# First attention: the causal mask of the maxima pass, moved from TensorE products into VectorE's maximum

### What does this kernel compute?

```python
q = (x @ Wq.T).reshape(N, L, H, D).transpose(0, 2, 1, 3)     # N 4, L 1024, H 16, D 16; k, v alike
q = _layernorm(q, gq, bq)
k = _layernorm(k, gk, bk)
scores = jnp.einsum('nhld,nhmd->nhlm', q, k) * SM_SCALE
causal = jnp.tril(jnp.ones((L, L), dtype=bool))
scores = jnp.where(causal, scores, NEG)                      # NEG = -1e30
attn = jax.nn.softmax(scores, axis=-1)
out = jnp.einsum('nhlm,nhmd->nhld', attn, v)
```

### What does the change do?

GpSimd sets up a constant `edge` of 128 x 512 at the start: zeros, and in its last 128 columns the mask (0 where the key is not after the query, -1e30 elsewhere). In a tile that ends on the diagonal VectorE takes the maximum with one instruction that adds the last n columns of `edge` to the scores, writes the sum over the scores in PSUM and puts the maximum of the sum into `mxp`. The other tiles keep the plain reduction. TensorE's two mask products of those tiles, with their weight loads, are gone. The mask of the transposed scores (L697) stays.

```diff
+        edge = sb("edge", [P, CHUNK])
...
                 set_constants(pool, c)
+                pool.memset(edge[:], 0.0)
+                pool.drain()
+                pool.affine_select(out=edge[:, CHUNK - P:], in_=edge[:, CHUNK - P:], compare_op=ALU.is_ge, fill=-1e30,
+                                   base=0, pattern=[[-1, P]], channel_multiplier=1)
...
                         for h in range(2):
-                            v.tensor_reduce(mxp[:, t, 2 * e + h, i:i + 1], dslot(step, h)[:, 0:n], AX_X, ALU.max
-                                            ).then_inc(s_dve, 1)
+                            got = dslot(step, h)[:, 0:n]
+                            peak = mxp[:, t, 2 * e + h, i:i + 1]
+                            if i * CHUNK + n == (t + 1) * P:
+                                v.tensor_tensor_reduce(got, got, edge[:, CHUNK - n:], 1.0, LOWEST, ALU.add, ALU.max,
+                                                       peak).then_inc(s_dve, 1)
+                            else:
+                                v.tensor_reduce(peak, got, AX_X, ALU.max).then_inc(s_dve, 1)
...
-                        edge = hi == (t + 1) * P
                         for h in range(2):
                             at = slice(KC * h, KC * h + KC)
                             last = pe.matmul(dslot(step, h)[:, 0:hi - lo], qT[at, u % 3, e, t * P:(t + 1) * P],
-                                             kT[at, u % 3, e, lo:hi], start=True, stop=not edge)
-                        if edge:
-                            for h in range(2):
-                                last = pe.matmul(dslot(step, h)[:, hi - lo - P:hi - lo], c["identb"][:], c["mask_q"][:],
-                                                 start=False, stop=True)
+                                             kT[at, u % 3, e, lo:hi], start=True, stop=True)
                         last.then_inc(s_deep, 2)
```

### Where does the old version spend its time?

One profiled execution on the slowest core, in us unless ns is written; L12 is line 12 of the kernel. 1 busy time (PEld: TensorE's weight loads), 2 busy tenths in 40 slices (PEclk: granted clock), 3 DMA queues, 4 the chain that ended last, 5 costly groups with the idle time before them and its releaser, 6 DMA issues. The chain is left out here.

```text
span 4156.2 us, 55566 instructions
## 1 busy us (share of the span) xinstructions
PE 3557.9 (86%) x21924; PEld 2566.7 (62%) x21924; DVE 2526.1 (61%) x3838; ACT 2219.6 (53%) x2873; POOL 994.3 (24%) x922
## 2 busy tenths in 40 slices
PE   4788888887999999996767777777775999999998
PEld 3445444445888889996323333333322888889998
DVE  4555555553443345554999999999897443335564
ACT  2454545554332234442888898899886332224443
POOL 3321223210002201113463262362320002210121
PEclk7999999998999999998787878888777999999999
DMA  3000000001001103432000000000001001012332
GB/s 116 1 1 1 1 1 1 1 1 61 6 20 37 33 33 111 105 87 73 1 1 1 1 1 1 1 1 1 1 1 61 6 6 40 28 47 79 95 90 54
DMA packets 86804, 124.91 MB, mean 30 GB/s; under 512 B 7767, under 2 KB 73257, under 8 KB 86544
## 3 DMA queue, kind: packets, MB, share of 16 engines
q1 hardware_dynamic: 68880, 100.18, 7.1%
q0 software_dynamic: 17664, 21.17, 3.1%
HBM read 85.15 MB, written 42.55 MB: 31 GB/s over the span
## 5 line engine op out<-in xcount | busy, mean ns | idle before, releaser
L487 DVE TENSOR_REDUCE a_mxp<-a_deep 128x1 f32<-128x512 f32 (+3 forms) x768 | 392.0, 552 | 348.4 <-PE a_deep L667 289.5
L1817 DVE TENSOR_TENSOR b_w<-b_w 128x2048 f32<-128x2048 f32 x256 | 582.5, 2307 | 22.9 <-ACT b_w L1895 14.7
L1854 ACT ACTIVATE b_w<-b_ring 128x1024 f32<-128x1024 f32 x512 | 480.7, 1053 | 85.5 <-PE b_ring L1937 85.0
L1925 PE MATMUL b_acc<-b_w,b_vg 128*32 128x512 f32 x2048 | 348.0, 762 | 157.3 <-DVE b_w L1817 157.2
L1895 ACT ACTIVATE b_w<-b_w 128x2048 f32<-128x2048 f32 x256 | 468.0, 1898 | 1.4
L1367 ACT ACTIVATE f1hid<-f1ring 128x512 f32<-128x512 f32 (+2 forms) x256 | 132.6, 518 | 577.6 <-PE f1ring L1447 560.6
L1367 ACT ACTIVATE f2hid<-f2ring 128x512 f32<-128x512 f32 (+2 forms) x256 | 132.6, 518 | 576.7 <-PE f2ring L1447 559.4
L586 ACT ACTIVATE a_prob<-a_wide 128x1024 f32<-128x1024 f32 (+1 forms) x320 | 294.1, 943 | 235.9 <-PE a_wide L697 162.2
L1285 DVE TENSOR_TENSOR f1hid<-f1hid,f1ring 128x512 f32<-128x512 f32 (+2 forms) x256 | 150.2, 587 | 440.2 <-ACT f1hid L1367 440.1
L1285 DVE TENSOR_TENSOR f2hid<-f2hid,f2ring 128x512 f32<-128x512 f32 (+2 forms) x256 | 150.2, 587 | 439.5 <-ACT f2hid L1367 439.4
L1937 PE MATMUL b_ring<-b_qT,b_kT 64*128 64x512 f32 x1024 | 258.6, 552 | 132.8 <-ACT b_w L1854 96.5
(11 more groups left out here) (340 smaller groups left out, 6940.1 us busy)
## 6 DMA issues: line engine op xcount, KB each, us to landing
X<-expert_in SPq DMA_DIRECT2D x16, 650.0 KB, 5.0
expert_in<-a_zeros SPq DMA_DIRECT2D x8, 650.0 KB, 10.8
X<-in_x SPq DMA_DIRECT2D x4, 1024.0 KB, 10.3
x_mid<-X SPq DMA_DIRECT2D x8, 512.0 KB, 3.2
f1raw_x<-in_rd SPq DMA_DIRECT2D x4, 1024.0 KB
f1raw_xf<-in_rg SPq DMA_DIRECT2D x4, 1024.0 KB, 4.9
f1raw_xf<-in_ru SPq DMA_DIRECT2D x4, 1024.0 KB, 7.0
f1raw_g<-in_rg SPq DMA_DIRECT2D x4, 1024.0 KB, 4.8
```

Source lines behind the costliest of these rows:

```text
L487: v.tensor_reduce(mxp[:, t, 2 * e + h, i:i + 1], dslot(step, h)[:, 0:n], AX_X, ALU.max).then_inc(s_dve, 1)
L1817: v.tensor_tensor(one(m), one(m), one(m), ALU.mult).then_inc(s_wts, 1)
L1854: s.activation(w[:, m, 2 * pair:2 * pair + 2, :].rearrange("p h n -> p (h n)"), slot(at + pair), ACT.Ln, scale=SHEP_EPS ** -2).then_inc(R. ...
L1925: last = pe.matmul(acc[32 * h:32 * h + 32, qc, :], vg[:, u % 2, h, x, :], w[:, x, h, :], start=(x == 0), stop=(x == TB - 1))
```

### What were the times without the change?

| | |
|---|---|
| median of 3 runs | 4165.74 us (4160.04 to 4166.01) |
| profiled execution | 4157.98 us, span 4156.2 us |
| busy over the span | PE 86%, DVE 61%, ACT 53%, POOL 24% |
| maxima pass (first and last reduction start) | 54.6 us to 929.3 us |
| busy in 300 to 800 us | PE 437.44, DVE 278.00, ACT 256.85, POOL 128.68 us |
| granted TensorE clock in 300 to 800 us | 0.96 |
| L487, reductions of the maxima pass | 768, 392.0 us busy |
| L667, mask products of the maxima pass | 512, median 229 ns |

### Faster or slower?

The kernel needs nearly the same time, 0.27% less.

The changed kernel takes 4151.18 us (median of 6 runs, 4146.5 to 4156.34) where the kernel before takes 4162.89 us beside it (4157.7 to 4167.02): a ratio of 0.9973, with a 95% interval of 0.996 to 0.9986. That is 11 us less, faster by 0.27%. The forecast was 4114 us, 52 us less.

The account below looks back on a forecast made before the run. The prediction took TensorE to set the pace in the first attention, busy 437.4 of 500 us. Its sum was 65 us saved less 11 for VectorE less 2 for GpSimd, some 52 us, giving 4114 us, range 4085 to 4165.

Parts of the forecast that it names:

- The direction: Whole program: faster with a chance of 0.77, the same 0.07, slower 0.16.
- the price of the new instruction: VectorE's masked maxima: joined addition and maximum 30 to 100 ns longer than the 686 ns reduction, in 512 of 768 reductions.
- VectorE's part: Masked maxima: 15 to 50 us more VectorE work, about a third reaching TensorE, 5 to 17 us; 11 in the sum.
- GpSimd's setup: Start of the kernel: two added GpSimd instructions cost 2 us at most, an estimate.
- TensorE's part of the sum: Score steps of the maxima: removing 256 mask pairs saves 56 to 77 us of TensorE's stream, 65 in the sum.
- nearly all of it on the path: TensorE's stream: nearly all of the 56 to 77 us from the removed mask pairs shortens the program.
- the price of the pairs: Score steps: a mask pair costs TensorE 0.30 us between score products; the mask alone holds the queue 0.22 us.
- The exchange of slots between the two engines gets no longer: TensorE and VectorE in the maxima: maxima start 0.2 to 0.3 us sooner, so the slot exchange does not lengthen by itself.
- The strongest way to slower: Joined instruction on PSUM takes two passes: 512 instructions grow by about 0.33 us, 171 us in all, time 4215 us.

### Why the prediction missed

**The direction and the price of the new instruction held.** The changed kernel was to be faster, and is, by 11 us (4151.18, inside the range of 4085 to 4165), a fifth of the 52 us of the forecast. The joined addition and maximum was to take 30 to 100 ns longer than the plain maximum; it takes 29 ns longer over 512 columns, and the read of its accumulator, 140 ns, mostly overlaps, so that a masked step of two maxima costs VectorE 0.11 us more. VectorE's part was to cost the program 11 us; alone, with TensorE's mask products kept, it cost 15 us. GpSimd's setup was to cost 2 us at most; its later work starts 0.93 us later.

**The step that failed is TensorE's part of the sum**: 256 pairs of mask products, 56 to 77 us of TensorE's stream, "nearly all of it on the path". With these products taken away and VectorE left as it was, the program came down by 30 us and not by 65. The sum put the fall of TensorE's clock at nothing and took the pairs as dearer than they were.

**The main cause is TensorE's clock, half or more of what is missing.** The sum took products at the full clock off a stream that would go on at the full clock. But in the clock records that begin between 50 and 930 us TensorE was at its lower level, 1.2 GHz, for 105.8 us before the change and for 204.8 us after it, and the mean granted clock there fell from 0.94 to 0.88. In one stretch where TensorE waits twice for VectorE, as long as before (0.92 and 0.73 us, before 0.94 and 0.80), it had less to do over the same steps: 2.40 us busy of 4.05, where it had been 2.69 of 4.43. There the clock fell after the change and not before it, and it stayed at half for 20.5 us. Over the whole program the clock went from 0.9105 to 0.9010 on the mean of the runs. Sixteen runs of the kernel before, which differ in clock, get 2.3 us longer for each 0.001 by which it is lower, so this fall is worth 22 us of the 41 that are missing (52 forecast, 11 measured), an estimate.

The runs bear it out from both sides. Taking the products away with nothing else changed brought the clock of 50 to 930 us to 0.90. Giving TensorE other products, without use, just where it stood brought the changed kernel back to 0.94 and 112.6 us at half; with these in both kernels the change was worth 23 us (ratios of 0.9962 and 1.0017 to the kernel before) and not 11, though the changed kernel still had the lower clock of the two (0.9114 and 0.9143), and TensorE's part alone 41 us and not 30. By the start of the second layer, in one execution each, the change was worth 4 us without the added products and 32 with them. The fall of the clock thus took some 20 to 28 us of the forecast 52, an estimate. The Trainium skill, "TensorE: Matmul & The Clock Gate", section "What's actually happening", puts it as "the default state is throttled, and activity releases the throttle"; the two traces agree, with 0.94 against 0.88 for the kernel that gives TensorE less to do.

In single units (one batch, four heads, 16 in all) the price shows. The changed kernel runs a unit in 51.09 us at a mean clock of 0.93 and its neighbour in 53.68 at 0.81; the kernel before took 51.18 at 1.00. With the added products the changed kernel ran the first in 49.28 at 1.00. The two units of the changed kernel (stretch, length; busy us and number of instructions of PE, PEld, DVE, ACT, POOL; then the clock):

```profile
721.19:772.28 51.09, 43.17 (x307) 23.60 (x306) 31.21 (x95) 28.08 (x39) 13.37 (x17) 0.93 0.00 1
667.51:721.19 53.68, 47.84 (x307) 25.31 (x306) 30.72 (x96) 28.21 (x39) 13.36 (x17) 0.81 0.00 1
```

Up to the fourteenth of its 24 maxima steps the unit of 51.09 us keeps the same time as that of 49.28, to 0.1 us (30.66 and 30.67 us from the unit's start); its clock is 1.00 up to 30.3 us and then falls, and the last step starts 1.82 us later (48.28 against 46.46 us).

**The rest is the price of the pairs.** At a held clock TensorE's part was worth 41 us and not 65. At full clock, in a unit with added products in both kernels, taking the pairs away saved 3.53 us in 16 pairs: 0.22 us each at most, the lower of the two prices that the forecast read off the trace (0.22 for the mask alone, 0.30 between two score products), not the 0.25 that its sum used; some 0.18 if the shorter end of the maxima (below) is taken out, an estimate. A unit that also projects the batch before gave 2.29 us only. The price of a pair depends on what follows. The kernel before, and then the changed kernel, in the same two places (start, duration):

```profile
680.21 0.39 PE L663 MATMUL a_deep<-a_kT,a_qT 64*128 64x256 f32 x2
...
680.52 0.28 PE L667 MATMUL a_deep<-mask_q,identb 128*128 128x128 bf16 x2
...
680.74 0.44 PE L691 MATMUL a_wide<-a_qT,a_kT 64*128 64x384 f32 x2
...
682.38 0.44 PE L663 MATMUL a_deep<-a_kT,a_qT 64*128 64x384 f32 x2
...
682.76 0.28 PE L667 MATMUL a_deep<-mask_q,identb 128*128 128x128 bf16 x2
...
682.88 2.82 PE L640 MATMUL a_wide<-a_wqkv,a_xnT 128*128 128x192 f32 x16
```

```profile
676.70 0.39 PE L672 MATMUL a_deep<-a_kT,a_qT 64*128 64x256 f32 x2
...
676.92 0.34 PE L696 MATMUL a_wide<-a_qT,a_kT 64*128 64x384 f32 x2
...
678.87 0.44 PE L672 MATMUL a_deep<-a_kT,a_qT 64*128 64x384 f32 x2
...
679.24 2.87 PE L650 MATMUL a_wide<-a_wqkv,a_xnT 128*128 128x192 f32 x16
```

From the score product to the next score product it was 0.53 us and is 0.22, a gain of 0.31. From the score product to the projection (128x192 columns, all 128 rows) it was 0.50 and is 0.37, a gain of 0.13. The columns are not the reason: with 384 columns too, a score product that follows comes after 0.28 us (744.43 to 744.71 in the changed kernel). A product on all 128 rows came 0.09 us later, and as the mask product is one as well, this pause is now the projection's.

**"The exchange of slots between the two engines gets no longer" missed, by little.** TensorE's idle time in front of the score products of the maxima pass rose from 89.8 to 100.6 us. Part of it shows where VectorE ends the maxima of a pair of heads with four small instructions: these took 2.60 us in one unit of the changed kernel and 1.49 us in the same place where the maxima were unmasked and plain; the last one took 1.09 us and not 0.18, ending with a GpSimd addition of 1.27 us. At full clock and with added products a unit lasted 49.28 us with the whole change and 48.17 with TensorE's part alone, and 49.14 with TensorE's part alone where the last instruction took 1.09 us there too. It is not so in every unit: by the start of the second layer (966.6 and 957.5 us) the masked maxima cost 9 us in all, near the 11 us of the forecast. The Trainium skill, "SBUF — State Buffer", section "SBUF: two separate sides", says of the port pair that VectorE and GpSimd share that it is held for a whole instruction by whichever starts first, GpSimd or a VectorE instruction that needs the pair (in a two-port mode, or with two inputs in SBUF); the 1.09 us agree, as the GpSimd addition started 0.22 us before and ended 0.04 us ahead of that instruction, but no run shows in which mode the instruction ran.

**The strongest way to slower did not come.** The joined instruction was feared to take two passes over its columns; 715 against 686 ns for 512 columns show one.

What stays open: why VectorE's longer maxima lower the clock (0.9067 over the program when they alone were changed), since TensorE waits hardly longer for them, 42.8 us against 42.1 from 300 to 800 us; and what they cost beside the mask products at a held clock, where a unit grew by 0.13 us, the start of the second layer moved by 1.5 us and the program grew by 7 to 11 us. In the kernel in which they alone were changed, two units with the same steps lasted 51.32 us at 1.00 and 58.41 at 0.80, so the steps of a unit alone do not decide on the clock.

### What carries over to other kernels?

Before work is taken off TensorE in a stretch where it also waits, look at the granted clock, and at how busy it will still be over the same steps: the stream that is left may run at half clock. Compare stretches that begin and end with the same instructions, as 1 us slices cut the same wait at different points. Run each part of a change alone, list the granted clock of every run, and compare units of the program at equal clock; runs of one kernel at different clocks give an estimate of the price of the clock. Products that only hold the clock have a price of their own, so they are measured in the kernel before as well.

### What did the runs show of the hardware?

Products without use, 14 of 128x512 columns in a unit, raised the clock of the changed kernel from 0.88 to 0.94 over 880 us, and still made it only 6 us faster, as they cost some 16 us themselves, an estimate from the kernel before with the same products. A unit that repeats the same steps in the same kernel can run at 1.00 or at 0.80, 51.32 or 58.41 us. The accumulator read behind a joined addition and maximum is a record of its own, 140 ns, most of which overlaps the next maximum: two masked tiles take 0.11 us more in all.
